# Pair products of 40 fields: odd output chunks stored from ScalarE's queue, even ones from SyncE's

**Trace summary.** The page is one execution under the profiler, slowest core; times in us unless marked ns, Lnnn a source line. Parts: engine busy times, 40 slices in busy tenths (PEclk is TensorE's granted clock), DMA queues, the critical chain, the costliest instruction groups (busy, mean ns, idle before and its releaser), DMA issues.

```text
span 254.4 us, 803 instructions
## 1 busy us (share of the span) xinstructions
PE 61.9 (24%) x248; PEld 31.2 (12%) x248; DVE 218.8 (86%) x156; ACT 33.4 (13%) x64; POOL 0.7 (0%) x6
## 2 busy tenths in 40 slices
PE   3799500605360144161700403100000000000000
PEld 2544200202040021120400101100000000000000
DVE  0999999999999999999999999999999999940000
ACT  3266200220400202023100220101000000000000
POOL 1000000000000000000000000000000000000000
PEclk9999975555587555756775655555555555555555
DMA  7999999999999999999999999999999999999995
GB/s 267 453 342 421 448 431 451 423 420 462 426 418 447 434 430 424 451 413 459 389 452 450 406 466 438 423 410 459 435 422 415 453 418 464 430 422 423 471 394 256
DMA packets 4052, 107.56 MB, mean 423 GB/s; under 512 B 592, under 2 KB 592, under 8 KB 720
## 3 DMA queue, kind: packets, MB, share of 16 engines
q1 hardware_dynamic: 3888, 107.48, 98.6%
q10 hardware_dynamic: 160, 0.03, 0.1%
HBM read 5.28 MB, written 102.24 MB: 423 GB/s over the span
## 4 chain that ended last, share of the span: by engine, by line
DVE 83%; issue 3%; DMA 2%; DVEq 0%; SPq 0%
DVE products L265 83%; DMA x_sb<-x_dram 2%; DVEq L53 0%; SPq L101 0%; DVEq L256 0%
## 5 line engine op out<-in xcount | busy, mean ns | idle before, releaser
L265 DVE TENSOR_TENSOR products<-xw_sb,x_sb 128x2496 f32<-128x2496 f32 (+12 forms) x156 | 218.8, 1485 | 6.7 <-DMA x_sb<-x_dram 6.7
L164 PE MATMUL xwT_ps<-xT_sb,w_twice 64*64 64x512 f32 x76 | 29.7, 871 | 88.4 <-ACT xT_sb L215 88.4
L227 ACT COPY xw_sb<-xw_ps 128x512 f32<-128x512 f32 x19 | 11.1, 590 | 127.9 <-DVE products L265 127.9
L172 PE MATMUL xw_ps<-ident,xwT_sb 128*128 128x128 f32 x76 | 17.0, 363 | 7.9 <-ACT xwT_sb L219 7.9
L164 PEld LDWEIGHTS xwT_ps<-xT_sb,w_twice 64*64 64x64 f32 x76 | 4.8, 171 | 93.7 <-ACT xT_sb L215 92.1
L156 PE MATMUL xT_ps<-ident,x_sb 128*128 128x128 f32 x76 | 15.5, 344 | 0.0
L172 PEld LDWEIGHTS xw_ps<-ident,xwT_sb 128*128 128x128 f32 x76 | 10.9, 180 | 30.4 <-issue 21.2
L156 PEld LDWEIGHTS xT_ps<-ident,x_sb 128*128 128x128 f32 x76 | 12.4, 183 | 1.7 <-issue 1.6
L219 ACT COPY xwT_sb<-xwT_ps 128x512 f32<-128x512 f32 x19 | 11.3, 596 | 4.5 <-PE xwT_ps L164 4.5
L215 ACT COPY xT_sb<-xT_ps 128x512 f32<-128x512 f32 x19 | 11.3, 594 | 1.2 <-PE xT_ps L156 1.0
L133 PE MATMUL first_ps<-w_twice,xT_sb 64*128 64x64 f32 x16 | 3.4, 429 | 2.2 <-DMA w_twice<-w_dram 1.9
(11 more groups left out here) (1 smaller groups left out, 0.1 us busy)
## 6 DMA issues: line engine op xcount, KB each, us to landing
out_dram<-products SPq DMA_DIRECT2D x3, 5088.0 KB, 24.3
out_dram<-products SPq DMA_DIRECT2D x2, 5120.0 KB, 24.3
out_dram<-products SPq DMA_DIRECT2D x2, 4992.0 KB, 26.1
out_dram<-products SPq DMA_DIRECT2D x2, 4960.0 KB, 16.8
out_dram<-products SPq DMA_DIRECT2D x2, 4896.0 KB, 17.1
out_dram<-products SPq DMA_DIRECT2D x2, 4672.0 KB, 23.2
out_dram<-products SPq DMA_DIRECT2D x2, 3840.0 KB, 21.5
out_dram<-products SPq DMA_DIRECT2D x1, 4736.0 KB, 19.9
```

The source lines that it names most:

```text
L164: last = nc.tensor.matmul(xwT_ps[n % 2][d_rows, :, :], w_twice[d_rows, :], xT_sb[d_rows, n % 2, :, :], start=True, stop=True)
L172: last = nc.tensor.transpose(xw_ps[n % 2][:, k, :], xwT_sb[:, n % 2, k, :], ident[:, :])
L227: nc.scalar.copy(xw_sb[:, g * GROUP * dim:(g + 1) * GROUP * dim].rearrange("p (k c) -> p k c", c=P), xw_ps[n % 2][:, :, :]).then_inc(xw_re ...
L265: last = nc.vector.tensor_tensor(products[slot][:, at:at + later * dim].rearrange("p (j e) -> p j e", e=dim), xw_sb[:, i * dim:(i + 1) * d ...
```

**Timings so far.**

- time, median of 3 runs (lowest to highest): 256.19 us (256.08 to 256.26)
- the profiled execution's own time: 256.18 us
- its span in the profile: 254.4 us
- VectorE busy: 218.8 us (86%)
- TensorE busy (matmul): 61.9 us (24%)
- ScalarE busy: 33.4 us (13%)
- bytes moved by DMA, rate over the span: 107.56 MB, 423 GB/s
- of these written to HBM: 102.24 MB

**Task.**

```
xw = einsum('bfd,de->bfe', inputs, w)          # inputs (512, 40, 64), w (64, 64)
p = xw[:, PAIR_I, :] * inputs[:, PAIR_J, :]    # all pairs i < j
return p.reshape(512, -1)                      # (512, 780 * 64)
```

**Modification.** SyncE stores the even chunks only. ScalarE stores the odd ones, from its own DMA queue, at places in its loop over the groups: `place` gives the step of the loop from the last group that the chunk reads, and the store stands there after the copy of the projected group and ahead of the copy back. Slots 0 and 2 then belong to SyncE's queue and slots 1 and 3 to ScalarE's. By this rule chunks 1, 3 and 5 are stored in steps 1, 2 and 3, chunks 7, 9, 11, 13 and 15 in steps 10, 11, 13, 15 and 16, and chunks 17, 19 and 21 after the last copy back.

```diff
+    def place(group):
+
+        ahead = 1 if group < groups - 2 else groups
+        return min(group + ahead, len(later_groups))
...
+    last_group_of_chunk = [max((t * groups + i // GROUP) for t, i, _ in chunk) for chunk in chunks]
+    odd_chunks_at = [[c for c in range(1, len(chunks), 2) if place(last_group_of_chunk[c]) == n]
+                     for n in range(len(later_groups) + 1)]
...
-            for c, pairs in enumerate(chunk_pairs):
+
+            for c in range(0, len(chunks), 2):
                 slot = c % SLOTS
                 sp.wait_ge(chunk_ready, c + 1)
                 sp.dma_start(out_rows[:, chunk_start[c] * dim:chunk_start[c + 1] * dim],
-                             products[slot][:, 0:pairs * dim]).then_inc(slot_free[slot], DMA_DONE)
+                             products[slot][:, 0:chunk_pairs[c] * dim]).then_inc(slot_free[slot], DMA_DONE)
...
+            def store_odd(c):
+                slot = c % SLOTS
+                act.wait_ge(chunk_ready, c + 1)
+                act.dma_start(out_rows[:, chunk_start[c] * dim:chunk_start[c + 1] * dim],
+                              products[slot][:, 0:chunk_pairs[c] * dim]).then_inc(slot_free[slot], DMA_DONE)
...
                 copy_projected(n)
+                for c in odd_chunks_at[n]:
+                    store_odd(c)
                 if n > 0:
                     copy_back(n - 1)
             copy_back(len(later_groups) - 1)
+            for c in odd_chunks_at[len(later_groups)]:
+                store_odd(c)
```

**Outcome.** New time over old: 1.0065, so slower.

| | before | after |
|---|---|---|
| time, median of 6 runs (lowest to highest) | 256.14 us (256.05 to 256.26) | 257.93 us (257.71 to 258.25) |
| ratio after/before, 95% interval | | 1.0065 (1.0055 to 1.0075) |
| span in the profile | 254.4 us | 256.0 us |
| VectorE busy | 218.8 us | 218.9 us |
| bytes moved by DMA | 107.56 MB | 107.56 MB |

What follows compares the result with a forecast made beforehand. The prediction took store traffic through the DMA engines to bound the kernel. It summed 256.2 us + 0 for bytes + 0 for idle DMA to 256.2 us, range 255.2 to 257.6.

Steps and rivals of the forecast that it cites:

- The stores bound the kernel, and the end is theirs: From 13 us DMA engines are always busy; after VectorE finishes at 225.5 us, some 28 us of stores remain, setting the end.
- Odd stores behind copies go out a few us late: In ScalarE's program, odd-chunk stores standing behind copies were expected to be issued a few us late.
- A backlog hides that: At the DMA engines, outstanding stores were to hide the late issues, as stores took 19.9 us at the median to land.
- the zero for idle DMA in the sum: In the forecast time, the change was to add 0 us of idle DMA to 256.2 us.
- two chunks or more outstanding: With this much store work pending, a few short slot waits of VectorE were not expected to empty the DMA engines.
- The strongest way to slower: DMA engines alternating between two streams lose 1% of their rate, giving 258.7 us; chance of slower by over 0.2%: 0.28.
- Older chunks land later, with a few short slot waits: Two queues share the engines; VectorE retakes a slot after about 33 us, against 28.4 us for the longest landing before.
- ScalarE's early copies come in time and the issues fit: Copies precede VectorE's need despite waits for chunks 3 and 5; issues cost ScalarE 3.7 us against 127.9 us idle.

**Why the prediction was wrong.**

The main cause of the measured outcome, shown: the store of chunk 7 (the eighth of the 23 pieces of the output, some 5 MB), now in ScalarE's program behind six copies, goes out at 69.60 us, 3.2 us after the chunk is ready. By then the DMA engines have almost finished the chunk before, and they stand idle for about 1 us, which shows as 157 and 39 GB/s in the two windows of 1 us from 68 us, where about 433 is the rule. They are the bound of the kernel and run at about 433 GB/s with and without the change, so they never catch up. With that one store moved forward the changed kernel takes as long as the kernel before (ratio 1.0004, 0.9989 to 1.0019). With that one store delayed in the kernel before, it takes 1.0063 times as long (1.0047 to 1.0079), against 1.0065 for the whole change.

Point by point:

- *The stores bound the kernel, and the end is theirs.* Right. VectorE ends its work at about the same time (last store issued at 225.5 us before, 225.7 after), and the loss comes from the DMA engines.
- *Odd stores behind copies go out a few us late.* Right for one store of eleven: chunk 7 by 3.2 us. Chunk 1 goes out 1.4 us after it is ready, chunk 11 0.5 us, and the other eight within 0.2 us.
- *A backlog hides that.* This step failed, and with it the zero for idle DMA in the sum. It took the median landing time (from a store's issue until its bytes have landed) of the whole run, 19.9 us, for the backlog at every moment. In the kernel before the landing time grows from store to store: 10.6 us for the first, 15.8 us for chunk 7, 28.4 us for the last. When chunk 7 was ready in the kernel after, at 66.4 us, chunk 5 had landed (at 61.0 us) and only a rest of chunk 6 was outstanding. Half of its last DMA packets had ended by 69.4 us, so the backlog was worth some 3.0 us. Against that stand the delay of 3.2 us and the time that a store takes to begin: issued at 69.60 us, it started its first packet at 70.44 us, 0.84 us later. As an estimate from these numbers, the term should have been 3.2 + 0.84 - 3.0 = 1.0 us; the packets show 1.04 us of idle engines. The words "two chunks or more outstanding" hold for the end of the run, not for 66 us.
- *The strongest way to slower, alternating between two streams at 1% less.* Not what happened. Both queues together move 433 GB/s from 180 to 210 us, as one did. The 409 GB/s from 13 to 30 us, from which the 1% was read, is 5.5% below 433, and it is no sign of two queues: in the kernel before a single queue carries the last of x and the stores there, and the kernel after shows the same 409. The Trainium skill, page "DMA: Bandwidth & Descriptors", section "Rules for kernel authors", says that spreading DMAs over several issuing engines brings no bandwidth, as they all run on the same 16 DMA engines and interleave. The trace agrees, with 433 GB/s before and after.
- *Older chunks land later, with a few short slot waits.* Right: the median landing rose from 19.9 to 26.9 us, and VectorE waited 0.5 us once. It cost nothing measurable, since 29 us of stores were still to drain after VectorE. The chain of waits led through that store with 33.4 us, which overstates it.
- *ScalarE's early copies come in time and the issues fit.* Right: the change adds no wait of VectorE for `xw_sb`.

What stays open: idle engines explain about 1.0 us (1.25 us by the windows) of about 1.7. The kernel before with only the one late store has the same 413 GB/s and nearly the same loss, so the rest goes with the late store rather than with the second queue. In the traces it stands at the very end: the last forty packets end 1.2 us later at the median than before (253.3 against 252.1 us), but the very last one 1.7 us later (255.1 against 253.4 us). Why the last packets spread more is not shown; with the store moved forward the profiled run has a wide spread too (median 252.2, last 254.2 us), without any hole. A cost of the second queue itself is bounded by the interval for the changed kernel with that store moved forward, at most 0.19% or about 0.5 us.

**What to carry to other kernels.**

In a kernel bound by DMA, ask of every store not how long its kind takes to land on average but how much is outstanding at the moment when it is issued; here the backlog was smallest early, and an idle moment of the DMA engines there was paid in full at the end. A store that moves to a compute engine's queue stands behind that engine's work in program order, so put it ahead of whatever waits for the same event. A second queue for stores brought nothing here, where one queue already kept the engines full.

**What the runs showed of the hardware.**

Two queues with several stores of about 5 MB each in flight move as much as one: 433 GB/s from 180 to 210 us in both kernels, while the single store takes longer to land (26.9 against 19.9 us at the median, and 25.7 us where two queues ran without the hole). When the engines were free, or about to be, a store's first packet started 0.83 to 0.84 us after its issue began (76.77 to 77.60 us with chunk 7 held back, 69.60 to 70.44 us in the change). That a hole of about 1 us in a run of 256 us can be read back in the time was not expected: the late store alone cost 0.63%, and holding the same store back further, until 87.6 us, cost 8.46 us for about 8.0 us of missing transfer.
